# Graph kernel: one-hot tiles of the accumulating stage written by comparisons per 128 columns instead of whole-tile comparisons

## The diff under test

`same` is written by four comparisons of 128 columns instead of one of 512, and each half of a `unit_hot` tile by a comparison of 128 columns instead of one for both halves: eight in a step instead of four. The values that vary by partition come as scalar operands (a column each, two for `unit_hot`) instead of a broadcast tensor. `unit_hot` compares iota minus the unit's offset with the row's mark, instead of mark plus offset with iota. A semaphore is also carried to another name, which the code of the change doesn't use.

```diff
-                        v.tensor_tensor(same[k][:, :, :], low[s.slot(NE, 1)][:, 1, :].bitcast(I16).rearrange("q (j p) -> q j p", j=TG),
-                                        g.srccol[:, bass.ds(s.at(1) * TG, TG)].unsqueeze(2).to_broadcast([P, TG, P]),
-                                        ALU.is_equal).then_inc(s_same, 1)
+                        ids16 = low[s.slot(NE, 1)][:, 1, :].bitcast(I16).rearrange("q (j p) -> q j p", j=TG)
+                        for j in range(TG):
+                            ins = v.tensor_scalar(same[k][:, j, :], ids16[:, j, :], g.srccol[:, bass.ds(s.at(1) * TG + j, 1)], None, ALU.is_equal)
+                        ins.then_inc(s_same, 1)
...
                         for m in range(UNITS):
-                            ins = v.scalar_tensor_tensor(unit_hot[b.slot(2, lag)][:, m, :, :],
-                                                         unit[b.slot(NU, lag)][:, m, :, F:F + 1].to_broadcast([P, UNIT // P, P]),
-                                                         so.unit_off[:, bass.ds(b.at(lag) * UNITS + m, 1)],
-                                                         g.iota_f[:, :].unsqueeze(1).to_broadcast([P, UNIT // P, P]),
-                                                         ALU.add, ALU.is_equal)
+                            for n in range(UNIT // P):
+                                ins = v.tensor_scalar(unit_hot[b.slot(2, lag)][:, m, n, :], g.iota_f[:, :],
+                                                      so.unit_off[:, bass.ds(b.at(lag) * UNITS + m, 1)],
+                                                      unit[b.slot(NU, lag)][:, m, n, F:F + 1], ALU.subtract, ALU.is_equal)
                         ins.then_inc(s_unit_hot, 1)
...
-            g.own_semaphores = s_rows, ..., s_low, s_hot
+            g.own_semaphores = s_rows, ..., s_low, s_hot, s_idx
```

More of the change, by code:

```diff
@@ L1999, in convolve @@
             bank_t, bank_left, bank_right, bank_own = g.bank[4], g.bank[5], g.bank[6], g.bank[7]
-            g.own_semaphores = s_rows, s_rate, s_by_type, s_weight, s_counts, s_tr, s_trc, s_mm, s_left, s_nodes, s_right, s_dst, s_low, s_hot
+            g.own_semaphores = s_rows, s_rate, s_by_type, s_weight, s_counts, s_tr, s_trc, s_mm, s_left, s_nodes, s_right, s_dst, s_low, s_hot, s_idx
         else:
@@ L2003, in convolve @@
             made = [sb(f"umade{k}", [P, R * F]) for k in range(2)]
-        s_fetched, s_rates, s_logs, s_weighted, s_wiped, s_turned, s_flat, s_mixed, s_tail, s_nodes, s_refined, s_saved, s_spread, s_idle = g.own_semaphores
+        s_fetched, s_rates, s_logs, s_weighted, s_wiped, s_turned, s_flat, s_mixed, s_tail, s_nodes, s_refined, s_saved, s_spread, s_idle, s_saved_odd = g.own_semaphores
         NCOL = g.NCOL
```

## The computation

```python
h = jnp.maximum(_layernorm(x), 0.0)
msg = h[src] * (shifted_softplus(edge_attr @ W1 + b1) @ W2 + b2)   # one row per edge
x = x + segment_sum(msg, dst, num_segments=12500)
...
h = relu(conv(h, src, dst, edge_type, ...)); x = x + conv(h, ...)  # the second layer, 8 edge types
```

## The kernel as it stood

| | |
|---|---|
| median of 3 runs | 7055.04 us (7050.9 to 7067.74) |
| profiled execution: its own time | 7061.2 us |
| its span | 7059.4 us |
| busy over the span | PE 72%, DVE 61%, ACT 31%, POOL 76% |
| accumulating part | about 1,391 to 2,620 us |

### One profiled run, no edit

One profiled execution on the slowest core, in us unless ns is written; L12 is line 12 of the kernel. 1 busy time (PEld: TensorE's weight loads), 2 busy tenths in 40 slices (PEclk: granted clock), 3 DMA queues, 4 the chain that ended last, 5 costly groups with the idle time before them and its releaser, 6 DMA issues. The chain is left out here.

```text
span 7059.4 us, 123441 instructions
## 1 busy us (share of the span) xinstructions
PE 5114.7 (72%) x30996; PEld 4169.4 (59%) x30996; DVE 4282.4 (61%) x12408; ACT 2153.6 (31%) x4186; POOL 5343.6 (76%) x5119
## 2 busy tenths in 40 slices
PE   4887788788888877666666666666677777667777
PEld 3666666667777767555555555555455555545555
DVE  7677777667776665666666666666444444444444
ACT  4666666644444434222222222222100000000000
POOL 5777777788888885777777777777677777777776
PEclk9999999999999988666666666666666666666666
DMA  5776666599999876222222222222222222222222
GB/s 159 182 185 181 182 183 163 152 185 186 187 187 188 184 147 199 57 58 58 58 57 57 58 60 58 58 58 56 54 60 59 59 60 59 59 60 59 59 59 54
DMA packets 816671, 749.51 MB, mean 106 GB/s; under 512 B 127989, under 2 KB 719249, under 8 KB 815637
## 3 DMA queue, kind: packets, MB, share of 16 engines
q1 hardware_dynamic: 576676, 400.15, 22.3%
q0 software_dynamic: 237296, 340.25, 21.6%
q10 hardware_dynamic: 1974, 0.95, 0.1%
HBM read 574.58 MB, written 165.86 MB: 105 GB/s over the span
## 5 line engine op out<-in xcount | busy, mean ns | idle before, releaser
L2081 POOL DMA_INDIRECT got<-h_dram,etcol x3322 | 3208.0, 966 | 1043.6 <-issue 1016.7
L2208 DVE SCALAR_TENSOR_TENSOR hacc<-bank,hacc 128x256 f32 (+1 forms) x3322 | 1189.2, 358 | 1872.9 <-PE bank L2093 802.6
L2093 PE MATMUL bank<-share,got 128*128 128x128 f32 x4436 | 1095.5, 396 | 894.9 <-DMA got<-h_dram,etcol 843.3
L2093 PEld LDWEIGHTS bank<-share,got 128*128 128x128 f32 x4436 | 915.5, 278 | 1202.2 <-DMA got<-h_dram,etcol 1150.7
L1607 POOL DMA_INDIRECT msg_dram<-total,idx x1008 | 978.4, 971 | 332.4 <-issue 271.2
L1622 POOL DMA_INDIRECT acc_dram<-total,idx x653 | 1042.3, 1596 | 207.8 <-issue 196.9
L2093 PE MATMUL bank<-hot,got 128*128 128x128 f32 x2208 | 544.3, 395 | 432.3 <-DMA got<-h_dram,etcol 406.4
L2159 ACT ACTIVATE hacc<-ones_f 128x2048 f32<-128x2048 f32 (+1 forms) x196 | 290.8, 1484 | 1847.3 <-DVE umade L2231 1847.3
L2093 PEld LDWEIGHTS bank<-hot,got 128*128 128x128 f32 x2208 | 453.5, 277 | 586.5 <-DMA got<-h_dram,etcol 561.4
L2112 PE MATMUL bank<-wrel,umade 128*128 128x128 f32 x3136 | 689.1, 408 | 3.5 <-DVE umade L2231 3.4
L2189 DVE TENSOR_SCALAR share<-iota_f,dstcol 128x128 f32<-128x128 f32 x2218 | 661.1, 299 | 15.3 <-PEq L1646 8.1
(11 more groups left out here) (267 smaller groups left out, 8204.0 us busy)
## 6 DMA issues: line engine op xcount, KB each, us to landing
edges<-in_edge_attr SPq DMA_DIRECT2D x415, 256.0 KB
unit<-msg_dram SPq DMA_DIRECT2D x616, 129.0 KB
got<-h_dram,etcol POOLq DMA_INDIRECT x3322
low<-rows_dram SPq DMA_DIRECT2D x164, 256.0 KB, 4.3
win<-split_dram SPq DMA_DIRECT2D x416, 96.0 KB
low<-rows_dram SPq DMA_DIRECT2D x252, 128.0 KB, 4.3
acc_dram<-zeros SPq DMA_DIRECT2D x200, 128.0 KB
made<-acc_dram SPq DMA_DIRECT2D x147, 128.0 KB, 3.6
```

Source lines behind the costliest of these rows:

```text
L2081: pool.indirect_dma_start(got[k][:, j, :], None, g.h_dram[which][:, :], bass.IndirectOffsetOnAxis(ap=source[:, c:c + 1], axis=0)).then_inc ...
L2093: ins = nc.tensor.matmul(columns[j][:, 0:P], got[k][:, j, :], equal, start=True, stop=True)
L2208: v.scalar_tensor_tensor(to, columns[j].rearrange("p (a n) -> p a n", n=NARROW), 1.0, to, ALU.mult, ALU.add).then_inc(s_sum, 1)
```

## A guess before measuring

POOL's four indirect DMAs were taken as the bound, 7.61 us a step, with DVE's added work inside its slack. Of 29 us by which POOL's issues exceed the undisturbed time, 11 us were to be won back, so 7044 us, range 7022 to 7068 us.

## Measured

The kernel needs nearly the same time, 0.28% less.

The kernel takes 7038.64 us (median of 8 runs, 7036.73 to 7047.65) against 7059.92 us of the kernel before (8 runs, 7050.9 to 7067.74). The ratio is 0.9972, 95% interval 0.9962 to 0.9983: about 20 us less. The profiled span went from 7059.4 to 7035.7 us.

What follows compares the result with a forecast made beforehand.

Steps and rivals of the forecast that it cites:

- What bounds the stage: Accumulating part, 153 steps between 1450 and 2615 us: POOL's four indirect DMAs set the pace, 7.61 us a step.
- DVE gets slower within its slack: Accumulating part: DVE's comparisons take 3.2 us instead of 2.36, about 0.8 us more a step, inside its idle time.
- One sum on this step: DVE's step without overlap: comparisons take 3.9 us, at most 0.2 us more than the idle time before the message.
- The danger named for the other side: Comparisons cost full 346 and 278 ns, DVE's step reaches about 7.9 us, kernel 7100 us; slower by over 0.3%: chance 0.13.
- Where a gain could come from: POOL's issues: mean 1599 against undisturbed 1552 ns, 29 us of the stage; a third to a half won back, 11 us.
- Why it comes: Accumulating part: DVE's wide two-tensor reads suspected of causing part of POOL's 47 ns an issue; one-tensor reads replace them.

## Afterwards

### Why the prediction was right

**What bounds the stage: right.** The prediction took POOL's four issues as the pace, 7.61 us a step. After the change POOL still waits for nothing but 9.4 us of DMAs, and the 22.5 us that its issues became shorter in all (1042.3 to 1019.8 us) are the 23.1 us that the stretch from its first to its last issue lost.

**DVE gets slower within its slack: right, in size too.** About 0.8 us a step were forecast from the durations of similar comparisons elsewhere in the kernel; measured are (2.23 + 0.92) - (1.67 + 0.69) = 0.79 us. They were paid out of DVE's idle time, which before the message alone fell from 175 to 69 us. One sum on this step was wrong: with no overlap between the comparisons DVE's step would have grown by 3.88 - 2.36 = 1.52 us, 0.4 us more than the 1.14 us of idle time before the message, and not 0.2 us more. The danger named for the other side, that DVE's step outgrows POOL's and the kernel takes 7100 us, did not come: DVE is busy 82% of the time.

**Where a gain could come from: right, its size too small.** The prediction set the mean of the issues (1599 ns) against their median (1552 ns), 29 us in all, and counted on winning back a third to a half of it, 11 us. That is the term that was mis-sized: POOL's issues became 22.5 us shorter in all, about three quarters, and the kernel 21 us faster. The time forecast, 7044 us, came out closer to the 7038.64 us measured than the gain did, and that was luck: it was counted from 7055.04 us, the median of 3 runs of the kernel before, and 8 runs give 7059.92 us. Twice the gain, from a start 5 us higher, ends 5 us lower.

**Why it comes: half right.** The prediction suspected wide reads of two tensors, and expected relief from reading one. Length counts for more. With two tensors still read, but in pieces of 128 columns, the mean issue already fell to 1572 ns, 26 of the 36 ns that the change brings; the last 10 ns come with reading one tensor. And reading one tensor does not free POOL: with `unit_hot` in one such instruction of 1024 columns the mean rose from 1562 to 1578 ns.

The main cause of the outcome is that a DVE instruction that reads SBUF alone, when it is under way at the moment when POOL begins an issue, keeps that issue waiting until it ends. Long ones are met more often and make POOL wait longer. In the kernel before, `same` (512 columns) and `unit_hot` (256), 1.04 ns a column, stretched the issues that began beside them to 1761 and 1663 ns in the mean and single ones to 2026 ns; beside anything else an issue takes 1552 to 1554 ns. The pieces of 128 columns, at half the time a column, hold none longer than 1660 ns. The number that shows it is from the kernel before with its four `unit_hot` instructions joined to one: DVE has 0.39 us less to do in a step, yet the longest issue goes to 2601 ns, the mean to 1662 ns, and the kernel is slower by a factor of 1.0063 (1.0046 to 1.008). There 76 of the 83 issues that begin inside `unit_hot` are lengthened by the time that it has still to run, less about 127 ns. So the change works twice in the same direction: it cuts the instructions, and it reads one tensor. In the 1024-column instruction one tensor shortens the whole from 1284 to 815 ns. In the short pieces it doesn't (347 and 343 ns); that their last 10 ns come from the halved time of a column is argued from the fit over the eight kernels, and no run separates it.

**Which half does it: both.** With `same` alone changed the ratio is 0.9978 (0.9968 to 0.9988), with `unit_hot` alone 0.9984 (0.9974 to 0.9993), with both 0.9972 (0.9962 to 0.9983). Alone they take 25 and 22 ns off the mean issue, together 36 and not 47; why they don't add up was not settled.

What POOL wants at the start of an issue, its indices or the place where it writes what it issues, no profile shows. That the two engines share a way to SBUF is inferred from the instructions that hold and those that don't: the softplus instruction of the step, `soft`, 750 ns with one operand from PSUM, held no issue (1.552 us on average beside it). The Trainium skill, "SBUF — State Buffer", section "SBUF: two separate sides", says that while VectorE runs an instruction in a two-port mode GpSimd can't write the descriptors of its DMAs. The rows here agree that POOL is kept out until a DVE instruction ends; they don't show from what, nor in which mode DVE was.

### What to carry to other kernels

Where GpSimd's indirect DMAs set the pace, look at the spread of one issue: a median at the minimum with a long tail (1544/1552/2026 ns) suggests that something holds single ones, and mean less median, times the count, is the most that is to be had. Then shorten the longest DVE instructions that read SBUF alone, by cutting them up or by giving an operand as a column, even if DVE has more to do for it: 0.8 us a step more bought 0.15 us of POOL's (36 ns x 4). Where DVE sets the pace and POOL waits, the same change should lose; no run here tried it.

### What the runs showed that was not expected

The holding goes both ways, but not for all kinds. The one-tensor comparisons of the kernel after take 327 ns at least, 343 in the median and 697 at most, `unit_hot`'s mean being 381. The two-tensor ones of the same width, beside the same POOL, are hardly ever held:

```profile
L1544 DVE SCALAR_TENSOR_TENSOR unit_hot<-unit,unit_off,iota_f x1232: 336/347/378, 1443.1 to 2594.3; 128x128 f32<-128x128 f32 x176
```

The trace shows when POOL has the way. Of the 1224 `unit_hot` comparisons of the kernel after, those that begin 0.4 to 0.8 us into an issue (247) take 526 ns in the mean. They take 0.62 us when they begin at the start of that stretch and 0.40 us near its end, so that nine in ten of them end 1.09 to 1.18 us into the issue wherever they began. The ones that begin earlier or later in an issue take 342 and 345 ns. Of the two-tensor pieces, the 230 that begin in the same stretch take 347 ns, like all others.

So a DVE instruction that reads one tensor from SBUF waits for POOL up to 354 ns, and one that reads two does not. By the mean, reading one tensor is even the slower way for 128 columns beside this POOL: `unit_hot` takes 381 against 347 ns and `same` 315 against 286 ns. The wait is seen on other one-tensor instructions too: `to_edge` (512 bf16 columns) takes 347 ns in the median and up to 683 in the kernel before.
